# Graph convolutions: column numbers read from PSUM, and a group reported done by a product of the next slot

### What does this kernel compute?

```python
def _sage_conv(x, src, dst, W_nbr, W_root, b):
    msgs = x[src]
    summed = jax.ops.segment_sum(msgs, dst, num_segments=N)
    deg = jax.ops.segment_sum(jnp.ones((src.shape[0], 1), x.dtype), dst, num_segments=N)
    agg = summed / jnp.maximum(deg, 1.0)
    return agg @ W_nbr + x @ W_root + b

h = jax.nn.relu(_sage_conv(x, src, dst, W1_nbr, W1_root, b1))
out = _sage_conv(h, src, dst, W2_nbr, W2_root, b2)
```

### What was edited?

The one-hot of a gathered group reads the column numbers from PSUM bank 7, where VectorE copies them at the start of each convolution. The dummy products move to a free column of bank 4. In slots of the middle part, `group_done` of the slot before is raised by a product that the slot makes anyway: the first of its `final` products (other than the last window's), or, in slots that have none, the first histogram or rank product of the sort. Explicit dummies remain in the first part, except its last slot, at the end of the last slot (which raises the count by 2), behind the sums of `sum_acc` and in `wide_tiles`.

```diff
@@ sum_by_window (VectorE)
                     v.scalar_tensor_tensor(onehot[:, ds(n % k.banks, 1), 0:n_tiles * P].rearrange("p a (t b) -> p (a t) b", b=P),
                                            bc(dst, P), wneg[:, ds(w, 1)],
-                                           rep(iota[:], n_tiles), ALU.add, ALU.is_equal).then_inc(k.onehot_ready, 1)
+                                           rep(PS[:, 7, 0:F], n_tiles), ALU.add, ALU.is_equal).then_inc(k.onehot_ready, 1)
@@ start of each convolution (VectorE)
+                step(v.tensor_copy(PS[:, 7, 0:F], iota[:]))
@@ sum_acc, conv_slot (TensorE)
-                    return mm(PS[:, 7, 0:1], ones_bf[:], ones_bf[:, 0:1], start=True, stop=True)
+                    return after_sums()
+
+                def after_sums():
+                    return mm(PS[:, 4, 448:449], ones_bf[:], ones_bf[:, 0:1], start=True, stop=True)
 
                 def conv_slot(part, s, b):
                     m, u = iteration(part, s, b), s % CS
                     n = slots_of(part)
+                    last_done = part == 1 or part == 2 and u < n - 1
...
                             ins = final(par, w)
                             if w == NT - 1:
                                 ins.then_inc(dn.final, 1)
+                            elif last_done:
+                                ins.then_inc(k.group_done, 1)
+                                last_done = False
...
                             for t in range(WT):
                                 ins = mm(PS[0:NT, 6, t:t + 1], winhot[s % 2][:, t, :], ones_bf[:, 0:1], start=True, stop=True)
+                                if t == 0 and last_done:
+                                    ins.then_inc(k.group_done, 1)
                             ins.then_inc(srt.hist_ready, 1)
...
-                            mm(PS[:, 6, 0:WT * NT], upper_bf[:], winhot[s % 2].rearrange("p a b -> p (a b)"), start=True, stop=False)
+                            ins = mm(PS[:, 6, 0:WT * NT], upper_bf[:], winhot[s % 2].rearrange("p a b -> p (a b)"), start=True, stop=False)
+                            if last_done:
+                                ins.then_inc(k.group_done, 1)
...
                     with pe.Fori(lo, hi):
                         sum_rows(lambda t: rows[:, r * GT + t, :], GT, ones_bf[:, 0:1])
-                    mm(PS[:, 7, 0:1], ones_bf[:], ones_bf[:, 0:1], start=True, stop=True).then_inc(k.group_done, 1)
+                    if part == 0 and s < END - 1:
+                        after_sums().then_inc(k.group_done, 1)
                     if part > 0 and u == n - 1:
                         pe.wait_ge(dn.acc_ready, m + c * ITEMS)
+                        if part == 2:
+                            after_sums().then_inc(k.group_done, 2)
                         sum_acc(m - 1).then_inc(dn.acc_summed, 1)
@@ wide_tiles (TensorE)
-                        mm(PS[:, 7, 0:1], ones_bf[:], ones_bf[:, 0:1], start=True, stop=True).then_inc(wide.used, 1)
+                        after_sums().then_inc(wide.used, 1)
```

### Where does the old version spend its time?

How to read it: one execution, slowest core, us unless ns; L and a number is a source line. 1 busy time by engine, 2 the same in 40 slices (tenths; PEclk the granted TensorE clock), 3 DMA queues, 4 the chain that set the end, 5 groups by cost and what they waited for, 6 DMA issues and landing times.

```text
span 4202.0 us, 61360 instructions
## 1 busy us (share of the span) xinstructions
PE 2674.4 (64%) x13970; PEld 1796.7 (43%) x14064; DVE 1882.5 (45%) x4242; ACT 1376.0 (33%) x2586; POOL 2392.8 (57%) x2444
## 2 busy tenths in 40 slices
PE   1777777758778777777777788884111212566549
PEld 0555555535445455444444444442111111566538
DVE  5645444545554555322222222235333333566648
ACT  4222222210000005222211212225777767566630
POOL 4565555266555551666666666663666667666640
PEclk9887778867787778888889889896555555777769
DMA  4233333335444432677777777775444444776648
GB/s 107 87 131 128 110 110 112 124 105 167 156 156 148 154 112 90 203 242 238 233 241 241 232 239 237 237 238 190 132 146 132 142 132 153 231 239 232 213 134 270
DMA packets 332754, 727.61 MB, mean 173 GB/s; under 512 B 63000, under 2 KB 126844, under 8 KB 328768
## 3 DMA queue, kind: packets, MB, share of 16 engines
q1 hardware_dynamic: 240304, 489.84, 34.7%
q0 software_dynamic: 90144, 212.00, 17.1%
q10 hardware_dynamic: 2160, 24.09, 1.7%
HBM read 450.61 MB, written 275.08 MB: 173 GB/s over the span
## 4 chain that ended last, share of the span: by engine, by line
PE 42%; issue 18%; ACT 14%; another core or an unknown queue 12%; DVE 8%; DVEq 3%; DMA 2%; SPq 1%; POOL 1%; ACTq 0%; POOLq 0%
PE PS L1845 9%; PE PS L1840 9%; PE PS L1687 6%; PE PS L1831 5%; PE PS L1677 4%; PE PS L1861 3%; ACT H L1069 2%; ACT arena L1072 2%; ACT arena L1078 2%; PE PS L1747 2%; PE PS L1672 1%; ACT arena L1083 1%; ACT L1078 1%; ACT L1083 1%
## 5 line engine op out<-in xcount | busy, mean ns | idle before, releaser
L848 POOL DMA_INDIRECT Q<-h_tab,src_i x860 | 854.4, 994 | 638.4 <-PE PS L1754 232.5
L877 POOL DMA_INDIRECT m_tab<-Q,pos_i x782 | 771.6, 987 | 401.3 <-issue 226.8
L1870 PE MATMUL PS<-ident,arena 128*128 128x128 f32 x784 | 203.8, 411 | 703.5 <-issue 365.4
L1687 PE MATMUL PS<-Q 128*128 x2456 | 460.3, 342 | 193.4 <-DVE arena L1209 71.9
L848 POOL DMA_INDIRECT H<-p_tab,src_i x398 | 381.1, 957 | 324.0 <-issue 120.4
L1053 ACT ACTIVATE arena<-PS,LB 128x512 f32<-128x512 f32 x392 | 243.1, 685 | 942.6 <-remote 657.6
L1687 PEld LDWEIGHTS PS<-Q 128*128 128x128 f32 x2456 | 391.0, 240 | 286.7 <-issue 283.7
L848 POOL DMA_INDIRECT arena<-p_tab,src_i x384 | 364.9, 950 | 215.2 <-issue 104.8
L1870 PEld LDWEIGHTS PS<-ident,arena 128*128 128x128 f32 x784 | 135.7, 208 | 767.5 <-issue 474.9
L1840 PE MATMUL PS<-H,Q 128*128 x1371 | 384.4, 412 | 111.1 <-issue 106.3
L1845 PE MATMUL PS<-arena,WC 128*128 128x512 f32 x784 | 421.7, 663 | 33.5 <-issue 33.3
(11 more groups left out here) (249 smaller groups left out, 4343.0 us busy)
## 6 DMA issues: line engine op xcount, KB each, us to landing
z_tab<-arena SPq DMA_DIRECT2D x196, 512.0 KB
Q<-z_tab SPq DMA_DIRECT2D x196, 512.0 KB
Q<-m_tab SPq DMA_DIRECT2D x234, 264.0 KB
arena<-in_edge_t SPq DMA_DIRECT2D x196, 256.0 KB
m_tab<-arena SPq DMA_DIRECT2D x45, 1056.0 KB
m_tab<-arena SPq DMA_DIRECT2D x14, 2112.0 KB
arena<-dst_tab SPq DMA_DIRECT2D x196, 128.0 KB
stats<-m_tab SPq DMA_DIRECT2D x58, 264.0 KB
```

What stands on the lines that cost most here:

```text
L848: nc.gpsimd.indirect_dma_start(row(s, k), None, table, bass.IndirectOffsetOnAxis(src_i[:, t:t + 1], 0)).then_inc(landed[s], 16)
L877: nc.gpsimd.indirect_dma_start(m_tab, bass.IndirectOffsetOnAxis(pos_i[:, t:t + 1], 0), mrow[:, s, k, :], None).then_inc(ms.scattered[s], 16)
L1687: ins = mm(pair_sums(m % k.banks, slice(0, F)), row(t), oh[:, t * P:(t + 1) * P], start=t == 0, stop=t == n_tiles - 1, skip_group_check=True)
L1870: ins = turn(PS[:, 2 + q, t * P:(t + 1) * P], msg_t[:, q, t * P:(t + 1) * P], ident[:])
```

### How long did it take before?

| what | value |
|---|---|
| time, median of 3 (lowest to highest) | 4200.63 us (4198.13 to 4202.08) |
| profiled execution: time, span | 4203.81 us, 4202.0 us |
| mean granted TensorE clock | 0.773 |
| TensorE busy, of the span | 2674.4 us, 64% |
| GpSimd busy | 2392.8 us, 57% |
| VectorE busy | 1882.5 us, 45% |
| ScalarE busy | 1376.0 us, 33% |

### What was predicted before the run?

The prediction took TensorE to set the pace in both convolutions. It summed 14 us from the dummies and 1 us from the one-hots to 15 us less, 4200.6 - 15 = about 4186 us, range 4172 to 4200.

### What happened to the run time?

Run time went up by 0.58%.

| | before | after |
|---|---|---|
| time, median (lowest to highest), 10 runs each | 4201.91 us (4185.4 to 4214.78) | 4225.06 us (4216.26 to 4234.68) |
| ratio, 95% interval | | 1.0058 [1.0041, 1.0075] |
| profiled execution, span | 4202.0 us | 4203.8 us |
| granted clock of the profiled execution | 0.773 | 0.774 |
| TensorE busy, in the profile | 2674.4 us | 2669.0 us |

The profiled execution of after took 4205.64 us, less than any of the ten timed here and 19 us under their median, so its trace shows the loss only in part.

What follows compares the result with a forecast made beforehand.

Steps and rivals of the forecast that it cites:

- The step on the one-hot: Gathered groups' one-hots, 754 to 741 ns with an operand in PSUM: 294 x 0.013 = 4 us of VectorE, perhaps 1 counts.
- The step on the dummies: Slot ends in both convolutions: about 206 dummies go, 0.11 us each, 22.7 us at most; 60% counted, some 14 us.
- The step on GpSimd's lead: GpSimd's ring of 8 groups: hearing later of freed buffers costs nothing, as it waited 232.5 us for reports.
- The danger named against the forecast: Reports behind the next slot's waits drain GpSimd's lead, 0.05 us lost in each of 206 slots: 4211 us; slower: 0.07.
- The step that TensorE sets the pace: Both convolutions: TensorE sets the pace, busy 154 of 200 us in the second, VectorE 103, GpSimd 114.

### Why was the prediction wrong?

The prediction was 15 us faster, 4186 us; measured was 4225.06 us, 23 us slower than before (1.0058 [1.0041, 1.0075]), and 0.30% slower in a second comparison.

**What makes the kernel slower.** Mainly that the one-hots read their column numbers from PSUM, together with what this needs (a copy of the numbers in each convolution, and another bank for the dummies that are left). With that part put back (the numbers in SBUF, no copies, the dummies in their old bank) and the new reports kept, the kernel took 1.0008 [0.9987, 1.0028] and 1.0017 [1.0001, 1.0033] of before in two comparisons. The change took 1.0058 and 1.0030, and two variants that keep the numbers in PSUM in both convolutions took 1.0045 and 1.0044. On one chip, beside each other, it was 4201.81 us with SBUF, 4209.07 us with PSUM, and 4215.95 us with the sort's 196 one-hots in PSUM too. So the move to PSUM costs 7 us there by the medians and 9.5 us by the means, with some 8 us of scatter to either side. The rest of the loss, about 2 to 8 us, goes with the new reports and the missing dummies, if it is there at all. The 23 us of the first comparison aren't all accounted for by these.

That it is the operand and not the copies or the dummies' bank is not shown by a time. With PSUM in the first convolution alone the kernel took 1.0018 of before, in the second alone 1.0025, too close to tell apart. What points to the operand is the idle time of TensorE ahead of the count-matrix products of the first convolution: 118.0 to 129.3 us in six profiles where its one-hots read SBUF, 136.0 to 151.2 us in five where they read PSUM. One of the six, with 129.3 us, has the copies and the new bank.

**The step on the one-hot** said that 294 of them get 13 ns shorter each, 4 us of VectorE, of which 1 us counts. The instruction did get shorter, but by 4 ns (752 to 748 ns in the median). What failed above all is the conclusion that the kernel then can't lose by it: the move was priced by the duration of the instruction alone. How the loss comes about stays open. It isn't the one-hot's duration. It doesn't look like GpSimd, whose gathers get shorter and which still waits for free buffers, 232.5 us before and 261.4 us after; but a run with 0.12 us of other work for each group of gathers (1.0044 of before) doesn't settle it, as that work mostly fell into those waits. TensorE's busy time in the second convolution looked like a sign (552 us with PSUM, 540 us with SBUF) and wasn't: with PSUM there alone it was 546 us, and in the kernel before it was 544 us. The granted clock was 0.770 with PSUM and 0.771 with SBUF. The operand in PSUM with the old reports wasn't tried, since the old dummy writes the same bank.

The Trainium skill, "SBUF — State Buffer", section "SBUF: two separate sides", says that VectorE in an operation with two SBUF inputs and GpSimd in one that reads SBUF share a pair of ports: whichever starts first has it for its whole instruction, and the other is blocked. The trace agrees. In the kernel before, the 113 gathers that start while a one-hot of 128x512 runs take 1118 ns in the mean, up to 1495 ns; after the change the 123 such gathers take 943 ns, at most 953 ns. All other gathers take 975 ns in the mean in both. One of each, before:

```profile
981.61 0.75 DVE L1219 SCALAR_TENSOR_TENSOR Q<-dst_f,wneg,iota 128x512 f32 x1 [0.21 <-issue]
...
981.98 1.20 POOL L848 DMA_INDIRECT Q<-h_tab,src_i  x1 [0.30 <-issue]
```

After:

```profile
1088.39 0.75 DVE L1219 SCALAR_TENSOR_TENSOR Q<-dst_f,wneg,PS 128x512 f32 x1 [0.20 <-issue]
...
1088.77 0.94 POOL L848 DMA_INDIRECT Q<-h_tab,src_i  x1 [0.30 <-issue]
```

So the change frees GpSimd, 994 to 970 ns over all gathers, but GpSimd waits for free buffers in both kernels, and the time isn't seen to help.

**The step on the dummies** took 0.11 us for each of 206, from the distance between its weight load and the next one, 22.7 us in all and 14 us after a discount. This term was mis-sized, and it is the one that carried the forecast. The weight load of a dummy runs while the sum products before it are still running. At a boundary in the second convolution the next slot's first product starts 1.03 us after the sum products began with a dummy between, 1.00 us without and 1.07 us with three: 0.02 to 0.03 us each, 206 x 0.03 = 6 us. With two more dummies in each of 216 slots the kernel took 19 us more (1.0041 [1.0024, 1.0058]), 0.044 us each, so taking 206 out could give some 9 us.

The Trainium skill, "TensorE: Matmul & The Clock Gate", section "Architectural detail: the array is 16× 32×32, not 1× 128×128", says that TensorE's queue can pull weight loads ahead of matmuls in flight. The trace agrees: in the kernel before, the load of a dummy starts at 1205.70 us, 0.10 us long, while the sum products ahead of it run until 1205.97 us:

```profile
1204.84 1.13 PE L1687 MATMUL PS<-Q 128*128 x8 [0.20 <-issue]
```

**Not even that came.** The kernel with the new reports and no dummies is not faster than before in either comparison (1.0017 and 1.0008). Some of a dummy's time seems to turn into idle time: ahead of the count-matrix products of the first convolution TensorE idled 118.0 us in the profile of before, 119.4 us with the report moved and the dummy kept, and 129.0 and 126.3 us with the dummy gone. But with three dummies it idled 124.2 us, so this isn't a plain exchange, and why nothing is won stays open. Whether the later report also costs something is inside the error of the runs: moved, with the dummy kept, it gave 1.0009 [0.9992, 1.0026].

**The step on GpSimd's lead** said that a later report costs nothing, as GpSimd is far ahead of TensorE. It held: GpSimd still waits 261.4 us for free buffers. The danger named against the forecast, that the late reports starve the gathers at 0.05 us in each slot (4211 us), isn't what happened; the time ended on that side for another reason.

**The step that TensorE sets the pace** held in that it is busy 154.85 of 200 us of a stretch of the second convolution after, 154.18 before. But with 42 products fewer in that stretch its busy time didn't fall, and that is a warning that a count of products is not a sum of time.

### What carries over to other kernels?

Price a tiny product by what the start of the next product moves, not by its busy time or by the distance of weight loads: here 0.03 us, against 0.17 and 0.11 us; adding some to every slot priced them at 0.044 us. Where engines wait for each other in turn, work that is taken out or put in may lie in a wait. The dummies that went won nothing, and a filler that stood ahead of a wait delayed little: before such a run is taken for a test, look in its trace for what follows the filler. An operand moved to PSUM isn't free because its instruction gets shorter: time the move by itself, apart from the rest of the change.

### What did the runs show of the hardware?

- A one-column product put between others delays the next by 0.02 to 0.03 us, at 0.17 us busy.
- A one-hot of 128x512 takes 752 ns with its column numbers in SBUF and 748 ns in PSUM, while the kernel as a whole gets some 0.2% slower with PSUM (4201.81 to 4209.07 us, the copies and the dummies' bank included).
- A gather by GpSimd that starts while a one-hot with both tensor operands in SBUF runs takes 1118 ns in the mean and up to 1495 ns; with one of the two in PSUM it takes 943 ns, at most 953 ns.
- The kernel before took 4146.67, 4199.86 and 4194.77 us in three comparisons. The first and the last are both recorded for chip 11, so the 1.2% between them isn't a difference between chips, and only times of one comparison are set beside each other.
